# Feed-forward stage of a decoder layer: the next step's similarities moved in front of the row matmuls, with six of their maxima

**Profile.** How to read it: one execution, slowest core, us unless ns; L and a number is a source line. 1 busy time by engine, 2 the same in 40 slices (tenths; PEclk the granted TensorE clock), 3 DMA queues, 4 the chain that set the end, 5 groups by cost and what they waited for, 6 DMA issues and landing times. The chain is left out here.

```text
span 1319.3 us, 32707 instructions
## 1 busy us (share of the span) xinstructions
PE 1168.6 (89%) x12762; PEld 909.4 (69%) x12762; DVE 1133.0 (86%) x2847; ACT 890.4 (67%) x1260; POOL 621.4 (47%) x520
## 2 busy tenths in 40 slices
PE   6778999999999999999999999999997839877778
PEld 4655676767777777777777767677776727767678
DVE  6547998999989899998999999898986688999984
ACT  5559788888888888888889878888884332212121
POOL 3215757577575667757567675667330310000000
PEclk9679999999999999999999999999999766556666
DMA  8107999999999999999999999999998300000000
GB/s 173 24 24 148 184 197 194 195 192 194 191 188 199 202 192 198 197 198 196 191 197 190 196 190 195 185 188 185 180 187 135 105 0 2 5 5 6 5 5 6
DMA packets 665392, 186.25 MB, mean 141 GB/s; under 512 B 653938, under 2 KB 662294, under 8 KB 664854
## 3 DMA queue, kind: packets, MB, share of 16 engines
q1 hardware_dynamic: 665238, 184.16, 81.1%
HBM read 19.97 MB, written 0.82 MB: 16 GB/s over the span
## 5 line engine op out<-in xcount | busy, mean ns | idle before, releaser
L1169 PE MATMUL ps<-pT,xa_hi 128*128 128x128 f16 x2288 | 381.2, 217 | 26.3 <-DMA pT<-p 25.9
L978 ACT ACTIVATE e<-ps,bias 128x1444 f32<-128x1444 f32 (+1 forms) x208 | 305.4, 1468 | 126.5 <-DVE bias L1051 125.2
L1165 PE MATMUL ps<-pT,xa_hi 128*128 128x128 f16 x2288 | 383.1, 217 | 6.3 <-ACT uT L1001 5.6
L1166 PE MATMUL ps<-pT,xa_lo 128*128 128x128 f16 x2288 | 383.1, 217 | 0.0
L1049 DVE TENSOR_REDUCE nmax<-ps 128x1 f32<-128x1444 f32 (+1 forms) x208 | 344.0, 1654 | 33.3 <-PE ps L1149 32.8
L1061 DVE TENSOR_TENSOR p<-e,p 128x1408 f16<-128x1408 f32 (+3 forms) x288 | 303.5, 1095 | 31.5 <-ACT p L986 30.4
L986 ACT ACTIVATE p<-e 128x1408 f16<-128x1408 f32 (+1 forms) x208 | 288.2, 1386 | 13.3
L934 POOL TENSOR_TENSOR p<-e,p 128x1408 f16<-128x1408 f32 (+1 forms) x128 | 196.6, 1557 | 181.6 <-ACT p L986 181.6
L1169 PEld LDWEIGHTS ps<-pT,xa_hi 128*128 128x128 f16 x2288 | 222.0, 98 | 33.9 <-DMA pT<-p 33.6
L1165 PEld LDWEIGHTS ps<-pT,xa_hi 128*128 128x128 f16 x2288 | 222.2, 98 | 30.0 <-issue 15.1
L1147 PE MATMUL ps<-xT_hi,q_hi 128*128 128x512 f16 (+1 forms) x624 | 229.0, 367 | 5.0 <-POOL q_lo L923 3.2
(11 more groups left out here) (235 smaller groups left out, 1938.8 us busy)
## 6 DMA issues: line engine op xcount, KB each, us to landing
raw<-in_ctx SPq DMA_DIRECT2D x16, 704.0 KB
pT<-p SPq DMA_TRANSPOSE x416, 4.2
f_wq<-in_L_ffn_w_q SPq DMA_DIRECT2D x1, 1024.0 KB, 5.0
f_wqt<-in_ffn_wq_t SPq DMA_DIRECT2D x2, 512.0 KB, 6.7
raw<-in_ctx SPq DMA_DIRECT2D x48, 18.0 KB
x_tok<-in_x SPq DMA_DIRECT2D x4, 200.0 KB
out_x<-ost SPq DMA_DIRECT2D x6, 128.0 KB, 2.0
wk_t<-in_wk_t SPq DMA_DIRECT2D x1, 512.0 KB, 10.0
```

What stands on the lines that cost most here:

```text
L978: act.activation(e32[t % E_BUF][rows, :], score_banks(t)[rows, 0:T], ACT.Exp, bias=bias[rows, t % N_BUF:t % N_BUF + 1]).then_inc(e_done, 1)
L1165: pe.matmul(out, hi, ph, start=n == 0, stop=False)
L1166: pe.matmul(out, lo, ph, start=False, stop=False)
L1169: pe.matmul(out, hi, pl, start=False, stop=False)
```

**Old kernel.**

| what | us |
|---|---|
| measured runs | 1322.28, 1323.63, 1325.7 |
| profiled execution, its time / its span | 1320.99 / 1319.3 |
| steps by the start of `oneh` | 1075.2, 1113.4, 1151.7, 1189.6, 1227.4, 1264.0, 1296.1 |
| VectorE busy in the step 1189.6 to 1227.4 | 35.12 of 37.80 |
| TensorE, same step: row groups and `hidden` between them | 1202.0 to 1222.5, granted clock 0.50 |
| TensorE, same step: the similarities | 1222.4 to 1226.1, granted clock 0.60 |
| TensorE, same step: no matmul | 1194.5 to 1201.9, granted clock 0.74 |
| `xcT` complete in step 0 | about 1059.6 |
| step 0: second `hidden`, then similarities of step 1 | 1060.15 to 1063.93, 1063.72 to 1066.64 |
| step 0, ScalarE: second `gel`, `idxw`, table load, `esc`, `simb` | from 1063.97, 1064.89, 1066.81, 1068.10, 1068.32 |
| a list's maximum on VectorE (16 in 1.58) | about 0.10 |

**Task.**

```python
def ffn(x):                                   # 1600 tokens x 128
    q = batch_norm(x @ w_q)                   # 2 sides x 8 heads x 128
    sim = einsum('pbnhd,hkpd->pbnhk', q, keys)        # 16 lists of 32 keys
    sx, ix = top_k(sim[0], 8); sy, iy = top_k(sim[1], 8)
    all_scores = sx[..., :, None] + sy[..., None, :]  # 64 pairs a head
    all_indices = ix[..., :, None] * 32 + iy[..., None, :]
    scores, pk = top_k(all_scores, 8)
    indices = take_along_axis(all_indices, pk)        # 8 of 1024 experts
    h = gelu(einsum('bnd,bnhkd->bnhk', x, down[indices]))
    h = softmax(scores) * h
    return einsum('bnhk,bnhkd->bnd', h, up[indices])
```

**Patch.** TensorE multiplies the similarities of step i + 1 right behind the first half of `hidden` of iteration i, ahead of all row matmuls. ScalarE copies them out behind `idxw` and ahead of the exponential. VectorE takes the first six of the 32 maxima of step i + 1 at the end of step i, between the last `wgt` and `oneh`. The number of matmuls, copies and maxima is the same.

```diff
@@ ScalarE
                 picks(i)
+                if i + 1 < NSTEP:
+                    sims_out(i + 1)
                 act.wait_ge(dsc_done, i + 1)
                 act.activation(esc[0:w, 0:nh, :, :], dsc[0:w, 0:nh, :, :], ACT.Exp).then_inc(esc_done, 1)
-                if i + 1 < NSTEP:
-                    sims_out(i + 1)
                 act.wait_ge(selT_ps, i + 1)
@@ VectorE, EARLY = 6
                     if i:
-                        for n in range(NB):
+                        for n in range(EARLY if hf == 0 else 0, NB):
                             ins = dve.max(top[0:w, hf, n, :], simb[0:w, hf, n, :])
...
                 if i:
                     weigh(i - 1, 3)
 
+                if i + 1 < NSTEP:
+                    dve.wait_ge(sim_done, i + 1)
+                    for n in range(EARLY):
+                        dve.max(top[0:step_shape(i + 1)[1], 0, n, :], simb[0:step_shape(i + 1)[1], 0, n, :])
+
                 dve.wait_ge(selT_done, 3 * i + 1)
@@ TensorE
                 hidden(i, 0)
+                if i + 1 < NSTEP:
+                    sims(i + 1)
                 if i:
                     expert_rows(i - 1, 0)
                     expert_rows(i - 1, 1)
...
                     expert_rows(i - 1, 2)
                     expert_rows(i - 1, 3)
-                if i + 1 < NSTEP:
-                    sims(i + 1)
                 turned(i)
```

More of the change, by code:

```diff
@@ L1184 @@
 NSTEP = -(-NT // STEP_TOK)
+EARLY = 6
 PAD = P + 4
```

**Outcome.** The edit hardly moved the run time (-0.33%).

| | before | after |
|---|---|---|
| median of 20 runs each, us | 1322.17 | 1319.03 |
| lowest and highest | 1317.67, 1327.41 | 1312.76, 1322.04 |
| profiled execution, time / span | 1320.99 / 1319.3 | 1317.06 / 1315.3 |

The ratio is 0.9967 with a 95% interval of 0.9954 to 0.9980: about 4.4 us faster (0.0033 x 1322), between 2.6 and 6.1. The two medians lie 3.1 us apart.

A forecast was written before the change was run, and what follows sets the result against it. The prediction took a step of about 38 us as a loop through VectorE (35.1 us busy) and TensorE. 5.6 + 1.3 - 3.0 - about 0.4 = 3.5 us gained, giving 1320.2 us, range 1315.5 to 1323.5.

The forecast's parts named there:

- The mechanism: In the loop through VectorE and TensorE, similarities leave the path from `sel` to `oneh`; 1.1 us gained in iteration 4.
- The way in which it could have come out slower: Steady steps, held by rows and `esc` alike, gain only 2 us while step 0 loses 4 to 5, giving 1326.
- The main cause: Before `oneh`, iterations 1 to 5: waits beyond a bare turning, about 5.6 us, vanish; least in the fifth.
- The new place is free: Before the rows, TensorE has room for the similarities in its gap of 7.4 us.
- the six early maxima: Between last `wgt` and `oneh`: just fit inside 1.37 us; gain less than their 0.6 us, as third `wgt` waits longer.
- The clock term: First rows, entered after a shorter TensorE gap, may run at the upper clock: perhaps 0.3 us a step, 1.3 in all.
- The loss in step 0: Second `hidden` ends about 2.0 us later behind the similarities, and the copy before `esc` adds 1.0: 3.0 us lost.
- The wait for the exponential: The earlier copy pushes `esc` 1.0 us later in iteration 4, just touching its reader; about 0.4 us lost in the sum.

**Why the prediction was right.**

The forecast was 1320.2 us, a gain of 3.5 us on the 1323.6 measured until then, within 1315.5 to 1323.5. Measured was 1319.03 against 1322.17: 3.1 us by the medians, 4.4 us by the ratio of the runs (2.6 to 6.1). That ratio is a gain of 0.33%. The forecast gave 0.55 to a change within 0.3% and 0.40 to a gain above it; the interval covers both. The mechanism held; two terms of the sum were off, and the size of one of them stays open. The way in which it could have come out slower, that the row matmuls and the exponential hold the steady steps so that these gain only 2 us, is not what the traces show: they gained 5.9.

**The main cause: the similarity matmuls, and with them their copy, no longer stand between the last row matmul and the use of the turned `sel`.** The forecast put 5.6 us on this. From the start of `sel` to the start of `oneh` the five full iterations took 3.36, 3.34, 2.89, 2.77 and 1.61 us before and 1.61 to 1.62 after: 5.9 us less in sum, and the five steps together became 5.9 us shorter. The matmuls are the root of it: in the kernel before, with the copy alone moved behind the copies of the turned `sel`, VectorE's waits before `oneh` stayed at 11.1 us (11.2 before, 1.9 after the change). The copy had a part, since it could start only when the late matmuls were done: before, it ended after the turning and held `oneh` by 0.3 to 0.6 us in each of four iterations, an estimated 2 of the 5.9 us. With the copy alone moved this does not show, because in that trace the similarities and the turning were granted less: in iteration 4 they took 4.4 us at 0.50 and 0.8 at 0.62, against 3.8 at 0.60 and 0.5 at 1.00 before. With the matmuls early, the copy's place in the program does not matter: with it put back behind the exponential, `sel` to `oneh` was 1.61 us all the same.

**The new place is free because TensorE idles there.** VectorE builds `oneh` and its companions for 12.35 us, and TensorE has to wait for them. In iteration 3 of the changed kernel the similarities take 2.3 us of it at a granted clock of 1.00 and 2.48 us of idling are left. With them done twice there, 0.31 us was left and the five steps took 182.0 us against 182.9. Put between the row groups, also away from the turning, they made the kernel 9 us slower than before (ratio 1.0067): VectorE's waits for the rows grew from 9.5 to 20.5 us.

**The maxima buy nothing.** The forecast gave the six early maxima no term of their own, as an earlier VectorE would only wait longer for the row matmuls. That held. The third `wgt` of iteration 4 waited 0.43 us before and 0.98 after, and from `oneh` to it the sum over five iterations went from 143.3 to 143.0. With all maxima back at the head of the step and the rest of the change kept, the five steps took 183.05 us against 182.87. VectorE is busy for most of a step (35.12 of 37.80 us in iteration 4 before), but from the first row matmul to the third `wgt`, 16 us, TensorE's row groups and the `hidden` between them set the time; in the rest VectorE does.

**The clock term was too large.** The forecast credited 1.3 us to rows that start at the upper clock. They do start there, for about 2 us of a 20 us stretch, but they run no faster. The windows of the kernel after, iteration 3 (us, TensorE busy and its matmuls, weight loads, VectorE, ScalarE, GpSimd, granted clock, share of the DMA engines, GB/s):

```profile
1161.50:1163.50 2.00, 2.00 (x31) 2.00 (x32) 2.00 (x21) 0.00 (x0) 0.00 (x0) 1.00 0.03 8
1165.00:1169.00 4.00, 4.00 (x65) 4.00 (x64) 4.00 (x50) 0.00 (x0) 2.16 (x3) 0.50 0.01 2
```

The timeline has 31 matmuls from 1161.50 to 1163.47, the start of the first to that of the last, so 66 ns from start to start at a granted clock of 1.00; and 65 from 1164.80 to 1168.94, so 65 ns, with 1165 to 1169 at 0.50. The 0.3 us a step that the forecast took for the upper clock was its author's estimate, which no run shows: up to the third `wgt` only 0.34 us was gained in all five iterations. Each of these matmuls moves 16 columns and has a weight load of 128, and both are busy throughout the two windows (2.00 of 2.00 us and 4.00 of 4.00). Which of the two sets the 65 ns is not shown.

**The loss in step 0 was forecast at 3.0 us and measured 0.8 in the profiled execution.** The 3.0 were 2.0 for the second `hidden` behind the similarities and 1.0 for the copy ahead of the exponential. The copy measured 0.92 to 1.0. The other part went with the granted clock. In the profiled execution of the changed kernel both sets of matmuls took 4.05 us at 1.00 and cost nothing, so step 0 lost 0.8 us. With the maxima alone put back they took 5.4 us at 0.75, and step 0 lost 2.2 (17.73 from `idxf` to `oneh` against 15.58). With the copy alone put back they took 6.8 us at 0.59, and step 0 lost 2.6 even without the copy ahead; with 0.9 for the copy added, that makes an estimated 3.5. So the price lay between 0.8 and about 3.5 us in the executions seen. Over the 20 runs, the 5.9 us of the steps less the 4.4 us of the ratio leave an estimated 1.5 us (-0.2 to 3.3) for step 0 and all the rest together, which covers the forecast too. The old order put back in step 0 alone gave a ratio of 0.9934, about 4 us below the changed kernel, but from four runs, and in its trace step 0 was only 0.19 us shorter (16.18 against 16.37); it does not settle the price. What set the clock of these matmuls is not shown: the three traces, with 1.00, 0.75 and 0.59, are of three kernels, profiled once each, with the same code up to that point.

**The wait for the exponential was about right.** The copy of the similarities now stands ahead of the exponential (`esc`), and the forecast took 0.4 us for VectorE's later sum of it. The distance from the third `wgt` to that sum grew by 0.26 us over five iterations (6.03 to 6.29), and went back to 1.20 to 1.22 us an iteration with the copy behind the exponential.

So the sum came near in part by luck, through two errors of opposite sign: 1.0 us too much gain for the clock, and in the profiled execution 2.2 us too much loss for step 0. The profiled execution lost 0.86 us behind the last `oneh`, in code that the change leaves alone; the same stretch took 23.1 to 24.2 us in the six other kernels that were run, so this is not put down to the change.

**What to carry to other kernels.**

Find, for each stretch of a pipelined loop, the engine that the others wait for there. Move an engine's work out of a stretch in which the others wait for it, into one where it waits itself. Here VectorE is busy 93% of a step, and still TensorE's row stretch bounds 16 of its 37 us: the same matmuls cost nothing ahead of the rows, 1.2 us a step ahead of the turning and 2.1 between the rows. Work moved off an engine that waits later in the same step, like the six maxima, only lengthened that wait here (9.5 us against 6.6). And look at the first iteration by itself: an order that is good in the loop put the second `hidden` there behind work whose operand was not yet ready (1.88 us of waiting for `xcT`).

**What the runs showed of the hardware.**

- Row matmuls of 16 columns with a 128-column weight load each came every 66 ns at a granted clock of 1.00 and every 65 at 0.50, in iteration 3 of the kernel after. The eight of a `hidden`, with 256 columns in f32, took 3.76 us at 0.50 in that iteration and 1.89 at 1.00 in step 0.
- In iteration 3 of the kernel after, with TensorE 100% busy by the profile, the row matmuls were granted 0.50 for most of their length: 1.00 from 1161.5 to 1163.5 us and 0.50 from 1165 to 1169; behind `hidden` 1.00 from 1174 to 1177 and 0.50 from 1178 on.
- The same 14 matmuls of step 0, behind the same code, ran at 1.00, 0.75 and 0.59 in the traces of three kernels and took 4.05, 5.4 and 6.8 us: a spread of 2.8 us, near the 4.4 us of the change. The start of step 0's `idxf` spreads by 3.7 us over the eight traces. One profile of each kernel would not show a change of this size by its span.
